# Inverse stages turned out of PSUM, their subtraction on VectorE, and a new order of the step

### What is the reference?

```python
xx = xprev - x
mix = tanh((x + xx * time_maa_x) @ time_maa_w1.T)            # 4 parts
xrg, xwa, xk, xv = x + xx * (time_maa + einsum(mix, time_maa_w2))
r, k, v = xrg @ receptance.T, xk @ key_w.T, xv @ value.T
g = tanh(xrg @ gate_w1.T) @ gate_w2.T
w, a, ma, mk, kk = ...                  # low-rank products, sigmoids, a norm per head
b = -kk * a
def step(S, inp):                       # per head, over 4096 tokens
    r_, w_, k_, v_, kk_, b_ = inp
    sab = einsum('bhvk,bhk->bhv', S, kk_)
    S = S * exp(w_) + sab * b_ + v_ * k_
    return S, einsum('bhvk,bhk->bhv', S, r_)
y = scan(step)
out = (groupnorm(y) + bonus) * g
mixed = out @ output.T
# experts: scores = xn @ centroids.T, top-k per expert, h + gelu(h @ w1 + b1) @ w2 + b2
return x + mixed + experts
```

### What does the change do?

Three things change in the mixing part. The turn of the estimate reads the two PSUM banks instead of `ew`, so it waits for TensorE and not for ScalarE's copy; the copy now waits for the turn. The subtraction from 2 I moves from GpSimd to VectorE, right behind the turn. And the lists of all engines get a new order: the stages stand earlier in the step (stages 1, 2 and 16 with both halves together), all keys are made ahead of the first lerp, the squares of D are made ahead of the keys' exponentials on ScalarE, and score u0 stands ahead of stage 8, u1 ahead of stage 16, and the other scores behind stage 16. Most other lines of the diff put existing pieces into named functions, which are called in the new order.

```diff
@@ -253,25 +253,25 @@
         nc.vector.tensor_copy(offset[:, :], psum[0][:, 0:E]).then_inc(dve.sem, dve.step("offset"))
 
         DVE_STEPS = (
-            "A.xx A.xxx0 A.xxx1 A.xxx2 A.xxx3 B.dq B.dk3 B.dk2 N.stats N.mv B.dk1 B.dk0 B.kb3 B.kk3 A.rated C.t1 A.lerp00 "
-            "A.lerp01 A.lerp02 A.lerp03 A.xf0 D.normed A.lerp10 A.lerp11 A.lerp12 A.lerp13 A.xf1 B.kb2 B.kk2 "
-            "B.kb1 B.kk1 B.kb0 B.kk0 B.bonus D.bonus D.gated C.t2 "
-            "A.lerp20 A.lerp21 A.lerp22 A.lerp23 A.xf2 C.uk B.u0.0 B.u0.1 B.u0.2 B.u0.3 B.u1.0 B.u1.1 B.u1.2 B.u1.3 A.lerp30 A.lerp31 A.lerp32 "
-            "A.lerp33 A.xf3 B.u2.0 B.u2.1 B.u2.2 B.u2.3 C.t4 B.u3.0 B.u3.1 B.u3.2 B.u3.3 N.shift N.var1 N.var2 C.yb C.yk B.u4.0 B.u4.1 "
-            "B.u4.2 B.u4.3 B.u5.0 B.u5.1 B.u5.2 B.u5.3 C.t8 B.ub B.y0.0 B.y0.1 B.y0.2 B.y0.3 B.y1.0 "
-            "B.y1.1 B.y1.2 B.y1.3 A.min C.z0 B.y2.0 B.y2.1 B.y2.2 B.y2.3 B.vT B.kT B.bT B.y3.0 B.y3.1 B.y3.2 B.y3.3 "
-            "D.acc C.rows0 C.shrunk0 C.state0 A.kkn B.y4.0 B.y4.1 B.y4.2 B.y4.3 C.z1 A.wmk A.g1 A.p2 A.fk B.y5.0 B.y5.1 B.y5.2 "
-            "B.y5.3 A.scan A.b A.k2 C.rows1 C.shrunk1 C.state1").split()
+            "A.xx A.xxx0 A.xxx1 A.xxx2 A.xxx3 B.dq B.dk3 C.t1 C.b1 B.dk2 B.dk1 B.dk0 N.stats N.mv B.kb3 B.kk3 A.rated B.kb2 "
+            "B.kk2 B.kb1 B.kk1 B.kb0 B.kk0 A.lerp00 A.lerp01 A.lerp02 A.lerp03 A.xf0 C.t2 C.b2 D.normed A.lerp10 A.lerp11 "
+            "A.lerp12 A.lerp13 A.xf1 B.bonus D.bonus D.gated C.t4 C.b4 A.lerp20 A.lerp21 A.lerp22 A.lerp23 A.xf2 C.uk "
+            "B.u0.0 B.u0.1 B.u0.2 B.u0.3 C.t8 C.b8 B.u1.0 B.u1.1 B.u1.2 B.u1.3 C.yb C.yk A.lerp30 A.lerp31 A.lerp32 "
+            "A.lerp33 A.xf3 B.u2.0 B.u2.1 B.u2.2 B.u2.3 B.u3.0 B.u3.1 B.u3.2 B.u3.3 N.shift N.var1 N.var2 B.u4.0 B.u4.1 "
+            "B.u4.2 B.u4.3 B.u5.0 B.u5.1 B.u5.2 B.u5.3 B.ub B.y0.0 B.y0.1 B.y0.2 B.y0.3 B.y1.0 B.y1.1 B.y1.2 B.y1.3 A.min "
+            "C.z0 B.y2.0 B.y2.1 B.y2.2 B.y2.3 B.vT B.kT B.bT B.y3.0 B.y3.1 B.y3.2 B.y3.3 D.acc C.rows0 C.shrunk0 C.state0 "
+            "A.kkn B.y4.0 B.y4.1 B.y4.2 B.y4.3 C.z1 A.wmk A.g1 A.p2 A.fk B.y5.0 B.y5.1 B.y5.2 B.y5.3 A.scan A.b A.k2 "
+            "C.rows1 C.shrunk1 C.state1").split()
         ACT_STEPS = (
-            "A.carried A.x B.ek3 C.S1 A.mix B.ek012 D.squares B.eq D.lnv N.lnv D.rstd N.rstd B.v C.S2 A.hid_g A.hid_w A.hid_a "
-            "D.affine0 D.affine1 D.affine2 D.affine3 A.hid_kkk A.hid_mk C.S4 A.exp_z A.tail A.k C.S8 A.tna A.tnma "
-            "A.thmk C.S16 A.sq N.xn B.e0 B.decay_end B.shrink C.u0 A.lp A.lns N.ln2 A.rs N.rs2 C.y0 C.u1 A.decayed A.r C.y1").split()
+            "A.carried A.x D.squares B.ek3 C.S1 A.mix B.ek012 B.eq D.lnv N.lnv D.rstd N.rstd C.S2 B.v D.affine0 D.affine1 "
+            "D.affine2 D.affine3 C.S4 A.hid_g A.hid_w A.hid_a C.S8 A.hid_kkk A.hid_mk C.S16 A.k A.exp_z A.tail A.tna A.tnma "
+            "A.thmk A.sq N.xn B.e0 B.decay_end B.shrink C.u0 A.lp A.lns N.ln2 A.rs N.rs2 C.y0 C.u1 A.decayed A.r C.y1").split()
         POOL_STEPS = (
-            "B.rk B.qu C.b1 B.qy C.faded0 C.b2 C.b4 C.b8 B.e1 A.lt B.us C.faded1 B.ys").split()
+            "B.rk B.qu B.qy C.faded0 B.e1 A.lt B.us C.faded1 B.ys").split()
         PE_STEPS = (
-            "A.x D.centre C.S1 A.mix A.scored D.var A.delta D.gate B.value C.S2 B.bonus A.gate1 A.low_wa A.delta3 B.u0 "
-            "B.u1 A.low_k C.S4 B.u2 A.key B.u3 A.decay C.S8 B.u4 B.u5 A.low2 C.S16 B.y0 B.y1 A.sums C.z0 B.y2 "
-            "B.y3 C.u0 C.y0 D.out B.y5 B.y4 C.z1 C.u1 A.recept C.y1").split()
+            "A.x C.S1 D.centre A.mix A.scored D.var C.S2 A.delta B.value D.gate A.gate1 B.bonus A.low_wa C.S4 A.delta3 B.u0 "
+            "A.low_k C.S8 B.u1 C.S16 B.u2 A.key B.u3 A.decay B.u4 B.u5 A.low2 B.y0 B.y1 A.sums C.z0 B.y2 B.y3 C.u0 C.y0 "
+            "D.out B.y5 B.y4 C.z1 C.u1 A.recept C.y1").split()
...
@@ -411,8 +411,11 @@
 
                 if k == 1 and c_was:
                     e.wait_ge(pe.old, pe.ago("C.S16"))
-                e.wait_ge(act.sem, act[f"C.S{k}"])
-                e.transpose(chunks(grow), rest_of(got["ew"])).then_inc(dve.sem, dve.step(f"C.t{k}"))
+                e.wait_ge(pe.sem, pe[f"C.S{k}"])
+                e.transpose(chunks(grow), rest_of(both_banks)).then_inc(dve.sem, dve.step(f"C.t{k}"))
+                e.wait_ge(dve.sem, dve[f"C.t{k}"])
+                e.tensor_tensor(chunks(grow), every_unit(wt["eye2"]), chunks(grow), ALU.subtract).then_inc(
+                    dve.sem, dve.step(f"C.b{k}"))
 
             def turn_scores(names):
 
...
@@ -604,7 +649,10 @@
             Ns, A, Bs, Cs, D = (n in on for n in "NABCD")
 
             def inverse_of(k):
-                e.wait_ge(pe.sem, pe[f"C.S{k}"])
+                if k == 16:
+                    e.wait_ge(pe.sem, pe[f"C.S{k}"])
+                else:
+                    e.wait_ge(dve.sem, dve[f"C.t{k}"])
                 if k == 1:
                     e.copy(rest_of(got["ew"]), rest_of(both_banks)).then_inc(act.sem, act.step("C.S1"))
                 elif k == 16:
...
-            def grow_of(k):
-                e.wait_ge(dve.sem, dve[f"C.t{k}"])
-                e.tensor_tensor(chunks(grow), every_unit(wt["eye2"]), chunks(grow), ALU.subtract).then_inc(
-                    pool.sem, pool.step(f"C.b{k}"))
...
                     else:
-                        e.wait_ge(pool.sem, pool[f"C.b{k // 2}"])
+                        e.wait_ge(act.sem, act[f"C.S{k // 2}"])
+                        e.wait_ge(dve.sem, dve[f"C.b{k // 2}"])
...
+            if Cs:
+                inverse_stage(2, 0)
+                inverse_stage(2, 1)
+            if A:
+                deltas()
+            if Bs:
+                value_of(3, 4).then_inc(pe.sem, pe.step("B.value"))
+            if D:
+                gate_of()
+            if A:
+                low("gate1", 0)
+            if Bs:
+                bonus_of()
+            if Cs:
+                inverse_stage(4, 0)
+            if A:
+                low("low_wa", 1)
+            if Cs:
+                inverse_stage(4, 1)
+            if A:
+                last_delta()
+            if Bs:
+                score("u", 0)
+            if Cs:
+                inverse_stage(8, 0)
+            if A:
+                low("low_k", 2)
+            if Cs:
+                inverse_stage(8, 1)
+            if Bs:
+                score("u", 1)
+            if A:
+                clear(e, "key")
+                key_of(0, 2)
+            if Cs:
+                inverse_stage(16, 0)
+                inverse_stage(16, 1)
```

More of the change, by code:

```diff
@@ L436, in state_of, with rates @@
                 e.tensor_tensor(col(state), col(grown), col(faded), ALU.add).then_inc(dve.sem, dve.step(f"C.state{c}"))
+            def rates():
+                e.wait_ge(pe.sem, pe["A.scored"])
+                e.wait_ge(act.old, act.ago("N.rs2"))
+                if "A.rated" in dve.was:
+                    e.wait_ge(rated_sems[(turn - 1) % SETS], 16 * B)
+                e.scalar_tensor_tensor(rated[:, :], BANK["rated"][:, 0:E], xn_rows[:, C:C + 1], offset[:, :],
+                                       ALU.mult, ALU.add).then_inc(dve.sem, dve.step("A.rated"))
@@ new lines, in normed_of, with bonus_of @@
+            def normed_of():
+                if "D.acc" in dve.was:
+                    e.wait_ge(out_sems[(turn - 1) % SETS], 16 * B)
+                e.wait_ge(act.sem, act["D.rstd"])
+                e.tensor_tensor(col(mixed), col(BANK["centre"]), col(rstd), ALU.mult).then_inc(dve.sem, dve.step("D.normed"))
+            def bonus_of():
+                e.wait_ge(act.sem, act["B.v"])
+                e.wait_ge(pe.sem, pe["B.bonus"])
+                e.tensor_tensor(col(bonuses[(turn - 1) % SETS]), col(BANK["bonus"]), col(v), ALU.mult).then_inc(
+                    dve.sem, dve.step("B.bonus"))
@@ new lines, in gated_of, with row_stats @@
+            def gated_of():
+                e.wait_ge(act.sem, act[f"D.affine{G - 1}"])
+                e.tensor_tensor(col(mixed), col(mixed), col(bonuses[(turn - 3) % SETS]), ALU.add).then_inc(
+                    dve.sem, dve.step("D.bonus"))
+                e.wait_ge(dve.sem, dve["D.bonus"])
+                e.wait_ge(pe.sem, pe["D.gate"])
+                e.tensor_tensor(col(mixed), col(mixed), col(BANK["gate"]), ALU.mult).then_inc(dve.sem, dve.step("D.gated"))
+            def row_stats():
+                e.wait_ge(rows_sems[(turn - 1) % SETS], 16 * B)
+                e.bn_stats(stats[:, :], x_rows[:, :]).then_inc(dve.sem, dve.step("N.stats"))
+                e.wait_ge(dve.sem, dve["N.stats"])
+                e.bn_aggr(mv[:, :], stats[:, :]).then_inc(dve.sem, dve.step("N.mv"))
@@ new lines, in row_shift @@
+            def row_shift():
+                e.wait_ge(act.sem, act["N.rstd"])
+                e.scalar_tensor_tensor(shift[:, :], mv[:, 0:1], -1.0, rstd1[:, :], ALU.mult, ALU.mult).then_inc(
+                    dve.sem, dve.step("N.shift"))
+                if "N.ln2" in act.was:
```

(233 more changed lines are left out.)

237 lines of the change are left out of this document (80 added, 157 removed).

### What does the profiler show before the change?

The page is one execution under the profiler, slowest core; times in us unless marked ns, Lnnn a source line. Parts: engine busy times, 40 slices in busy tenths (PEclk is TensorE's granted clock), DMA queues, the critical chain, the costliest instruction groups (busy, mean ns, idle before and its releaser), DMA issues. The chain is left out here.

```text
span 6631.5 us, 244569 instructions
## 1 busy us (share of the span) xinstructions
PE 5824.3 (88%) x111176; PEld 4057.1 (61%) x111176; DVE 3675.6 (55%) x9004; ACT 1990.0 (30%) x3595; POOL 1312.2 (20%) x1156
## 2 busy tenths in 40 slices
PE   6888888888888888888888888887399999999999
PEld 5676666677666676667667766666244444444443
DVE  5676667666676667667666767665423223322400
ACT  3343333333333334334343443333000000000000
POOL 1222222221222222222121222122202202211210
PEclk8899999988999899989998999898599999999999
DMA  1000000000000000000000000000211211121120
GB/s 57 19 16 16 21 17 16 19 19 16 18 21 16 16 22 16 16 20 19 16 18 20 16 18 21 16 16 14 92 32 59 91 58 64 60 91 45 65 70 13
DMA packets 108640, 211.12 MB, mean 32 GB/s; under 512 B 25552, under 2 KB 26704, under 8 KB 107088
## 3 DMA queue, kind: packets, MB, share of 16 engines
q1 hardware_dynamic: 92240, 144.91, 7.5%
q0 software_dynamic: 15360, 50.48, 2.3%
HBM read 144.60 MB, written 50.72 MB: 29 GB/s over the span
## 5 line engine op out<-in xcount | busy, mean ns | idle before, releaser
L387 DVE COPY_PREDICATED time_raw<-time_known,w_bank 128x96 f32<-128x96 int32 (+6 forms) x3072 | 826.6, 274 | 787.8 <-PE w_bank L894 701.9
L1662 PE MATMUL moe_bank<-moe_w,moe_hidden 128*128 128x512 f32 x2048 | 928.7, 596 | 0.0
L1649 PE MATMUL moe_bank<-moe_hT,moe_w 128*128 128x512 f32 x2048 | 924.5, 594 | 0.8 <-DVE moe_hT L1549 0.8
L879 PE MATMUL w_bank<-time_ew,time_grow 32*32 32x64 f32 x32768 | 482.9, 243 | 334.0 <-POOL time_grow L783 310.0
L1649 PEld LDWEIGHTS moe_bank<-moe_hT,moe_w 128*128 128x128 f32 x2048 | 386.7, 191 | 472.1 <-issue 470.9
L879 PEld LDWEIGHTS w_bank<-time_ew,time_grow 32*32 32x32 f32 x32768 | 395.8, 120 | 456.4 <-issue 429.7
L1570 ACT ACTIVATE moe_hidden<-moe_bank,moe_b 128x512 f32<-128x512 f32 x256 | 175.9, 687 | 1628.1 <-PE moe_bank L1649 1628.1
L1662 PEld LDWEIGHTS moe_bank<-moe_w,moe_hidden 128*128 128x128 f32 x2048 | 379.4, 190 | 429.5 <-issue 428.1
L783 POOL TENSOR_TENSOR time_grow<-time_eye,time_grow 128x512 f32<-128x512 f32 x256 | 323.0, 1262 | 1580.9 <-DVE time_grow L415 1580.9
L894 PE MATMUL w_bank<-time_keys,time_queries_u 32*32 32x160 f32 x8192 | 378.3, 317 | 121.7 <-DVE time_mixed L493 113.3
L894 PE MATMUL w_bank<-time_keys,time_queries_y 32*32 32x160 f32 x8192 | 407.1, 344 | 16.9 <-DVE time_mixed L553 12.1
(11 more groups left out here) (226 smaller groups left out, 9689.3 us busy)
## 6 DMA issues: line engine op xcount, KB each, us to landing
moe_w<-in_w SPq DMA_DIRECT2D x64, 1024.0 KB, 7.5
mid_xn<-time_xn_rows SPq DMA_DIRECT2D x128, 129.0 KB, 2.6
time_x_rows<-in_x SPq DMA_DIRECT2D x128, 128.0 KB, 2.6
time_base<-in_x SPq DMA_DIRECT2D x128, 128.0 KB, 3.1
mid_acc<-time_mixed SPq DMA_DIRECT2D x128, 128.0 KB, 2.7
mid_scores<-time_rated SPq DMA_DIRECT2D x128, 2.0 KB, 1.7
moe_b<-in_b SPq DMA_DIRECT2D x8, 256.0 KB, 11.6
time_receptance<-in_w_receptance SPq DMA_DIRECT2D x1, 1024.0 KB, 4.9
```

The lines of the kernel that those rows point to most:

```text
L387: e.copy_predicated(by_raw[:, "uy".index(q), n0:n1, :, 0:8 * j + 8], known[:, "uy".index(q), :, :, mine].to_broadcast([P, n1 - n0, 2, 8 * ...
L879: mm = e.matmul(both_banks[to, n * 2 * N + taken.start:n * 2 * N + taken.stop], by[rows, blk(n)], got["ew"][rows, n * 2 * N + taken.start: ...
L1649: got = e.matmul(up[now % 3][:, :], w1[:, g * F + k * P:g * F + (k + 1) * P], hT[x % 2][:, g * CAP + half * HALF:g * CAP + (half + 1) * HA ...
L1662: got = e.matmul(down[t][:, :], hidden[now % 4][:, t * P:(t + 1) * P], tile(w2, k), start=k == 0, stop=k == FC - 1)
```

### How fast was the old version?

| | before |
|---|---|
| time, median of 3 runs | 6649.87 us (6649.55 to 6651.34) |
| profiled execution, its own time | 6633.48 us |
| span of the profile | 6631.5 us |
| TensorE matmul busy | 5824.3 us (88%) |
| VectorE busy | 3675.6 us (55%) |
| ScalarE busy | 1990.0 us (30%) |
| GpSimd busy | 1312.2 us (20%) |

### What was expected?

The prediction took TensorE's chain in the mixing part as the bound: 6.5 us of waits go, 2.5 us come, the clock returns 0.5 us; net 4.5 us over 64 steps, 6650 - 288 = 6362 us, range 6240 to 6500.

### What happened to the run time?

New time over old: 0.9415, so faster.

The kernel after takes 6258.37 us (median of 4 runs, 6252.96 to 6264.8) against 6649.71 us before (median of 4): ratio 0.9415, 95% interval 0.9399 to 0.9432. That is 391 us less, 6.1 us for each of the 64 tiles, and inside the predicted range; the predicted gain was 288 us. The profiled execution took 6257.5 us, and its span is 6255.7 us. The profiled execution of before was 16 us shorter than its median, so the two spans differ by less than the medians, 375.8 us.

The account below looks back on a forecast made before the run.

Parts of the forecast that it names:

- The waits of 4.7 us a step for the subtraction go: Inverse stages in the mixing part: TensorE's waits for GpSimd's subtraction, 99.7 us in 21 steps, go with a shorter hand-over.
- Moving the subtraction to VectorE is part of the gain: Hand-over between inverse stages: subtraction takes 0.69 us on VectorE beside the 1.03 us copy, instead of 1.25 us on GpSimd.
- The wait of 1.8 us a step at the scores goes: Scores in the mixing part: making keys before the first lerp takes most of TensorE's 38.6 us wait for VectorE.
- About 6.5 us of waits a step can go: TensorE in the mixing part: waits for the subtraction and at the scores can go, about 6.5 us a step together.
- New waits of 2.5 us a step: Mixing part: allowance of 2.5 us for keys ahead of the first lerp, and low_wa and low_k close before their lerps.
- The clock gives back 0.5 us a step: Behind the scores' gap, granted clock 0.63 over 8.6 us: a denser TensorE gets some back, counted as 0.5 us.

### Why was the prediction right in direction and too small?

The main cause of the measured outcome: each inverse stage on TensorE was followed by a hand-over of about 3 us over three engines, and TensorE waited at its end (99.7 us in 21 steps). Two things take it off TensorE's path, and the full gain needs both: a new order, in which other products cover the hand-over (165 us by itself), and the turn read straight from PSUM (another 261 us in the new order, where the subtraction stays on GpSimd). And TensorE runs at its full clock for more of the time. 391 us went (6649.71 us to 6258.37 us). In the profiles, 199.7 us of 375.8 us are less idle time of TensorE, and 176.1 us are the same 111176 matmuls running faster. In the table, "both operations" are the turn out of PSUM and the subtraction on VectorE; each ratio is to the kernel before as it ran beside that kernel (6649.71 to 6670.29 us).

| kernel | us | ratio to before | idle of TensorE, us | matmuls busy, us |
|---|---|---|---|---|
| before | 6649.71 | 1 | 807.2 | 5824.3 |
| both operations, old order | 6933.16 | 1.0399 | 968.4 | 5967.4 |
| the same, D's squares first | 6854.68 | 1.0278 | 945.6 | 5914.6 |
| new order alone | 6495.4 | 0.9748 | 784.2 | 5710.2 |
| new order, subtraction on VectorE | 6454.6 | 0.9676 | 743.5 | 5709.9 |
| new order, turn out of PSUM | 6234.84 | 0.9361 | 601.2 | 5632.2 |
| after: all three | 6258.37 | 0.9415 | 607.5 | 5648.2 |
| after, first lerp ahead of the keys | 6174.33 | 0.9268 | 573.7 | 5605.2 |

Point by point:

- **The waits of 4.7 us a step for the subtraction go.** Right: 99.7 us in 21 steps before, none after. The reason given was only half of it. The prediction put it on the shorter chain (copy, turn and subtraction of about 3 us down to 1.7 us), with other products put between the stages as a help. With the shorter chain alone, in the old order, the kernel got slower, 6933.16 us: the turn of stage 8 still stood behind VectorE's masks, stage 16 still waited 3.50 us, and ScalarE's copy, which now waits for the turn, held up everything behind it in ScalarE's list. Moving D's squares out from behind it left 6854.68 us, still slower than before. In the new order the turn out of PSUM also frees VectorE: with the new order alone VectorE stood 126.9 us (2000 to 3500 us) before its turns for ScalarE's copies, and all that follows the turn in its list came later; the prediction had no term for that.
- **Moving the subtraction to VectorE is part of the gain.** Wrong. With the turn out of PSUM and the new order, GpSimd doing it gives 6234.84 us against 6258.37 us with VectorE doing it. The copy to `ew` of 1.01 us runs beside the subtraction, and the products between the stages cover nearly all of either length: all idle time ahead of the stages' products with `grow` is 64.3 us with GpSimd and 41.5 us with VectorE. Only with the turn behind the copy did the faster subtraction help, by about 41 us.
- **The wait of 1.8 us a step at the scores goes.** Right in outcome, not in reason. The prediction had it go because the keys are made before the first lerp. But in the step of before, VectorE had made the last key at 2432.62 and then, after one more product, stood idle for ScalarE's affine steps, as it did for 37.0 us in the 21 steps; score u1 started at 2436.39, when D's gating on VectorE (the row at 2435.65, to 2436.34) had emptied its PSUM bank:

```profile
2432.33 0.29 DVE L372 TENSOR_TENSOR time_keys<-time_keys,time_k 128x128 f32<-128x128 f32 x1
2434.93 0.69 DVE L489 TENSOR_TENSOR time_mixed<-time_mixed,time_bonus 128x512 f32<-128x512 f32 x1 [1.71 <-ACT time_mixed L686]
```

After, that gating ends at 2443.56 and score u1, now ahead of stage 16, starts at 2449.98. With the first lerp put back ahead of the keys VectorE doesn't hold up the scores u either.

- **About 6.5 us of waits a step can go.** The prediction left out one more wait of before, which the new order takes away by making D's squares first on ScalarE: 25.1 us in 21 steps, 1.2 us a step.

```profile
PE w_bank L1005 <- ACT time_sq L652: 25.1, 20, 1.4
```

- **New waits of 2.5 us a step.** Right in kind and somewhat small: the waits for the lerps (69.9 us), the bonus product's bank (9.3 us) and the deltas (6.9 us) are 86.1 us in 23 steps, 3.7 us. The idle time fell by 199.7 / 64 = 3.1 us a step, where 6.5 - 2.5 = 4.0 us was forecast.
- **The clock gives back 0.5 us a step.** This is the term that was off most: the same matmuls took 176.1 us less, 2.75 us a step. The mean granted clock rose from 0.91 to 0.96 between 1500 and 2500 us. One step of before had three stretches at 0.66 to 0.69, together 21.1 us long; one step after has two, 0.54 and 0.67, together 11.1 us. Over 2000 to 3500 us, in slices of 2 us, stretches below 0.95 fell from 49 in 21 steps to 30 in 23 steps. Eight matmuls of 128 x 128 took 1.06 us ahead of the wait at the gate product (the first product that needs the first lerp) and 2.05 us behind it. The prediction had such a stretch in hand, 8.6 us at 0.63, and yet priced it at 0.5 us. Putting the first lerp ahead of the keys took away most of the gate product's wait, and of the 76.8 us that the span shrank, 43.0 us were faster matmuls. The price is not a fixed share of the idle time: the new order alone took 23.0 us of idle time and 114.1 us of matmul time away, and the turn out of PSUM on top of it 183.0 us and 78.0 us. Of the two levels of the clock, 1.2 and 2.4 GHz, a stretch that reads 0.54 lies nearly all at the lower. The Trainium skill, "TensorE: Matmul & The Clock Gate", section "What's actually happening", states these two levels and that recent activity of the engine chooses between them; by that rule, the traces agree in the main, as the 2.05 us against 1.06 us show and as the two stretches after stand behind gaps of 3.12 and 1.55 us, though a gap of 2.11 us in the kernel with the first lerp moved had no slow matmuls behind it.

So the total is 3.1 us less idle and 2.75 us of faster matmuls, 5.9 us a step where 4.5 us was forecast; 64 steps make 376 us, the difference of the two profiled spans, which it must, as a span is idle time and busy time. That the measured time lies inside the range owes something to luck: the idle time was forecast 0.9 us a step too high, the clock 2.25 us too low, and the two partly cancel.

What stays open: 25.3 us in 23 steps of the kernel after are idle time inside the inverse stages for which the profile shows no releaser; in one step all 128 matmuls of stage 16 are in the trace, with a gap of 1.55 us ahead of the last 15, and ScalarE's copy of their result starts only behind them, at 2456.00, so this gap is no lack of records. What TensorE waited for isn't shown. The turn out of PSUM without the move of the subtraction was not run in the old order, and of the many moves in the new order only the first lerp's place was tried by itself. Why the new order alone speeds up the matmuls so much more than it cuts the idle time is open.

### What carries over to other kernels?

When a copy that other work stands behind is made to wait for a step on another engine, look at where that step stands in its engine's list first: the same two operations cost 2.8% with the turn late in VectorE's list (6854.68 us) and took the kernel from 6495.4 us to 6258.37 us, 3.6%, with the turn early. Price a wait of TensorE with the stretch at the lower clock behind it, read from the granted clock of the windows of one step; here that was in all about as much again as the idle time (176.1 us beside 199.7 us), though it varied much from one part of the change to another. And test each part of a change alone: the subtraction on the faster engine was worth nothing once the other two parts were in place (6258.37 us with it, 6234.84 us without).

### What did the runs show of the hardware that was not expected?

VectorE and GpSimd slow each other down here, and the new order walks into it. The two key products of 128 x 384 that took 0.55 and 0.56 us before take 1.42 and 1.44 us after, where they run beside GpSimd's two query products, and the query products grow from 1.19 us to 1.65 and 1.51 us. The next key product, 128 x 256, takes 0.84 us instead of 0.42 us. That is 0.87 + 0.88 + 0.42 = 2.2 us more on VectorE right ahead of the first lerp, enough for most of the 3.12 us that TensorE then waits, though no run took away this alone. With the order alone the same products take 1.42 and 1.44 us too, so it comes with the order and not with the operations; with the first lerp ahead of the keys they are back at 0.55 and 0.56 us, and VectorE's busy time is 118.0 us less than in the kernel after, so part of that kernel's gain can come from this. VectorE's busy time rose by 288.7 us, where 256 subtractions of 0.69 us are 177 us. The Trainium skill, "SBUF — State Buffer", section "Who interferes with whom", states that a VectorE instruction with both inputs in SBUF contends with a GpSimd instruction that reads SBUF, as its second input comes through the read interface that the two engines share. These traces agree, with 1.42 us against 0.55 us for one product.
